# First batch element of a two-layer transformer kernel: the stacked queries in two buffers, three of four row tiles by DMA, and another order of the expert weights' loads and splits

## The diff under test

The query stack becomes two buffers, `q_head` (tile 0) and `q_rest` (tiles 1 to 3), each with its own scratch in DRAM. For element 0 TensorE makes only tile 0, in four quarters; `q_rest` goes through DRAM, in three writes and three reads. The load of w3 is issued after those writes have landed, that of w1 after the reads have. GpSimd makes each low part one instruction per expert, and starts each weight's lows only after a certain tile's maxima have been split. Element 0's row-maximum parts, transposes, exact units (eight instead of six) and value steps (three instead of one) stand elsewhere in the order of the maxima, the filler matmuls are 30 instead of 60, and w2, `f2` and the next `x` are loaded after the last maxima. Elements 1 to 3 write and read their query stack in two pieces, and their maxima go in as two sets of three small DMAs.

```diff
-ROW_BANKS = (7, 4, 4, 5)
+ROW_BANKS = (4, 7, 4, 5)
...
-STACK_FIRST = [("k", 0, 0), ("k", 0, 1)] + [("q", t, half) for t in range(NT) for half in range(2)]
-SIN_STACK, ROW_STACK, HI_STACK = 3, 5, (5, 5, 5, 6)
+STACK_FIRST = [("k", 0), ("k", 1)] + [("q", n) for n in range(4)]
+STACK_BANKS = (4, 6, 4, 5, 6, 7)
+O_FIRST = (9, 11, 15)
+EARLY_UNITS = 8
...
-N_HOLD = 60
+N_HOLD = 30
...
-        qstack = sb("qstack", [P, NH, S], BF16)
+        q_head = sb("q_head", [P, NH, P], BF16)
+        q_rest = sb("q_rest", [P, NH, S - P], BF16)
...
+        def q_tile(t):
+
+            return q_head[:] if t == 0 else q_rest[:, :, (t - 1) * P:t * P]
...
+                for scr, stack in zip(q_scr, q_stacks):
+                    for c in range(PARTS):
+                        sp.dma_start(stack[PARTS * HD * c:PARTS * HD * (c + 1)].rearrange("p h n -> p (h n)"),
+                                     scr.rearrange("a d h n -> (a d) (h n)")).then_inc(qk_in, 16)
...
+                sp.wait_ge(act_mrow, 1 * b + NT)
+                for n, stack in enumerate(q_stacks):
                     for a in range(PARTS):
-                        sp.dma_start(qstack[ROWS + a:ROWS + a + 1],
-                                     mparts[NH * a:NH * (a + 1), :]).then_inc(m_in, 16)
+                        sp.dma_start(stack[ROWS + a:ROWS + a + 1],
+                                     mparts[NH * a:NH * (a + 1), Q_COLS[n]]).then_inc(m_in[n], 16)
+
+            def restack_max_first(t):
+                sp.wait_ge(act_mrow, t + 1)
+                for a in range(PARTS):
+                    sp.dma_start(q_tile(t)[ROWS + a:ROWS + a + 1],
+                                 mparts[NH * a:NH * (a + 1), t * P:(t + 1) * P]).then_inc(m_first[t], 16)
...
+            for a in range(PARTS):
+                if a < PARTS - 1:
+                    sp.wait_ge(act_part, 2 * a + 1)
+                else:
+                    sp.wait_ge(dve_qk, 1)
+                sp.dma_start(q_scr[1][a].rearrange("d h n -> h d n"), qparts[:, a, Q_COLS[1]]).then_inc(q_late_out, 16)
+            sp.wait_ge(q_late_out, 16 * PARTS)
+            sp.wait_ge(w_zero, 2)
+            sp.wait_ge(w_cleared, 1)
+            for c in range(PARTS):
+                sp.dma_start(q_rest[PARTS * HD * c:PARTS * HD * (c + 1)].rearrange("p h n -> p (h n)"),
+                             q_scr[1].rearrange("a d h n -> (a d) (h n)")).then_inc(q_late_in, 16)
+            for t in range(NT):
+                restack_max_first(t)
+            load_x(1)
...
-            sp.wait_ge(w_up_in[0], 16)
-            sp.wait_ge(w_up_in[1], 16)
...
-            gp.memset(qstack[64:P, NH // 2:NH].rearrange("p h n -> p (h n)").bitcast(FP32), 0.0).then_inc(w_zero, 1)
+            gp.memset(q_head[64:P].rearrange("p h n -> p (h n)").bitcast(FP32), 0.0)
+            gp.memset(q_rest[64:P, NH // 2:NH].rearrange("p h n -> p (h n)").bitcast(FP32), 0.0).then_inc(w_zero, 1)
             pool.wait_ge(w_zero, 1)
             gp.memset(kstack[ROWS:ROWS + PARTS].rearrange("p h n -> p (h n)").bitcast(FP32),
                       TWO_ONES).then_inc(w_zero, 1)
             pool.wait_ge(w_zero, 2)
-            pool.wait_ge(w_first, 16 * N_FIRST)
-            pool.wait_ge(w_v, 32)
+            pool.wait_ge(w_out, 32)
             for w in (1, 0):
+                if w == 1:
+                    pool.wait_ge(q_late_out, 16 * PARTS)
+                else:
+                    residual_x(0)
+                    pool.wait_ge(q_late_in, 16 * PARTS)
                 gp.dma_start(stage[:, w], (w1, w3)[w][0:E].rearrange("e d n -> d e n")).then_inc(w_up_in[w], 16)
-            pool.wait_ge(w_in, 16 * N_SMALL)
-            residual_x(0)
 
             for n, (w, part) in enumerate(((1, 0), (1, 1), (0, 0), (0, 1))):
                 pool.wait_ge(w_hi, n + 1)
-                gp.tensor_tensor(up_parts(up_lo[w])[part], staged[w][part], up_parts(up_hi[w])[part].bitcast(FP32),
-                                 ALU.subtract).then_inc(w_lo, 1)
+                if part == 0:
+                    pool.wait_ge(dve_mrow, 1 + n // 2)
+                low, raw, high = up_parts(up_lo[w])[part], staged[w][part], up_parts(up_hi[w])[part].bitcast(FP32)
+                for e in range(low.shape[1]):
+                    last = gp.tensor_tensor(low[:, e], raw[:, e], high[:, e], ALU.subtract)
+                last.then_inc(w_lo, 1)
             pool.wait_ge(w_hi, 5)
+            pool.wait_ge(dve_mrow, 3)
             gp.tensor_tensor(f1_lo[:], f1[:], f1_hi[:].bitcast(FP32), ALU.subtract).then_inc(w_lo, 1)
...
-            for n, (which, t, half) in enumerate(STACK_FIRST):
-                pair = (4, 6)[n % 2]
...
-                    dst = qstack[0:TERMS * HD, NH // 2 * half:NH // 2 * (half + 1), t * P:(t + 1) * P]
-                    made = ps[0:TERMS * HD, pair:pair + 2, :].rearrange("p a (h n) -> p (a h) n", n=P)
+                    dst = q_head[0:TERMS * HD, G * part_of:G * (part_of + 1), :]
+                    made = ps[0:TERMS * HD, STACK_BANKS[n], :].rearrange("p (h n) -> p h n", n=P)
                 sc.activation(dst, made, ACT.Copy).then_inc(act_stack, 1)
-                if n == SIN_STACK:
+            for n, (w, piece) in enumerate(highs):
+                if n == 1:
+                    max_rows(0, 0)
+                if n == 2:
                     act.wait_ge(w_dve, W_TURNS)
                     sc.activation(th[:, 4:6, :], th[:, 2:4, :], ACT.Sin, scale=TURN).then_inc(w_act, 1)
                     load_table(ACT.Exp, 1)
-                for i, (w, piece) in enumerate(highs):
-                    if HI_STACK[i] == n:
-                        act.wait_ge(w_up_in[w], 16)
-                        sc.activation(up_parts(up_hi[w])[piece], staged[w][piece], ACT.Copy).then_inc(w_hi, 1)
-                if n == ROW_STACK:
-                    max_rows(0, 0)
-            max_rows(0, 1)
-            act.wait_ge(w_in, 16 * N_SMALL)
+                act.wait_ge(w_up_in[w], 16)
+                sc.activation(up_parts(up_hi[w])[piece], staged[w][piece], ACT.Copy).then_inc(w_hi, 1)
+            act.wait_ge(w_f1, 16)
             sc.activation(f1_hi[:], f1[:], ACT.Copy).then_inc(w_hi, 1)
...
                     exps(b, n)
+                    if first(b) and n == 0:
+                        max_rows(b, 1)
                     if first(b) and n == 2:
                         max_rows(b, 2)
-                    if first(b) and n == 7:
+                    if first(b) and n == EARLY_UNITS:
                         max_rows(b, 3)
...
                 if which == "k":
                     for i in range(2):
                         for a in range(PARTS):
...
+                    for i in range(G):
                         for a in range(PARTS):
-                            last = mm(ps[0:TERMS * HD, pair + i // 4, cols(i % 4)], sel_q[:, a, NH // 2 * half + i, :],
-                                      qparts[:, a, cols(t)], start=(a == 0), stop=(a == PARTS - 1))
+                            last = mm(ps[0:TERMS * HD, STACK_BANKS[n], cols(i)], sel_q[:, a, G * part_of + i, :],
+                                      qparts[:, a, 0:P], start=(a == 0), stop=(a == PARTS - 1))
...
-                        pe.wait_ge(act_stack, ROW_STACK + 1)
-                    elif t == 1:
-                        pe.wait_ge(act_stack, len(STACK_FIRST) - 1)
+                    if t < 2:
+                        pe.wait_ge(act_stack, len(STACK_FIRST))
                     elif t == 2:
                         pe.wait_ge(act_mrow, 2)
                     elif t == 3:
-                        pe.wait_ge(act_exp, FIRST_UNIT[2])
+                        pe.wait_ge(act_exp, EARLY_UNITS)
...
                     if n == 0:
                         pe.wait_ge(act_stack, len(STACK_FIRST))
-                    elif n < FIRST_UNIT[2]:
+                    elif n < EARLY_UNITS:
                         pe.wait_ge(act_exp, n)
-                    elif n < FIRST_UNIT[2] + 2:
+                    elif n < EARLY_UNITS + 2:
                         pe.wait_ge(dve_max, NG)
...
             def first_tiles():
 
-                for n in range(4):
+                for n in range(5):
                     stack_first(n)
+                pe.wait_ge(dve_part, 3)
                 pe.wait_ge(act_stack, 4)
-                for j in TILE_GROUPS[0]:
+                scores_for_max(0, TILE_GROUPS[0][0])
+                stack_first(5)
+                pe.wait_ge(act_stack, 6)
+                scores_for_max(0, TILE_GROUPS[0][1])
+                pe.wait_ge(q_late_in, 16 * PARTS)
+                for k, j in enumerate(TILE_GROUPS[1]):
                     scores_for_max(0, j)
-                for n in (4, 5):
-                    stack_first(n)
-                pe.wait_ge(act_stack, 6)
-                for j in TILE_GROUPS[1]:
-                    scores_for_max(0, j)
-                transpose_max(0, 0)
-                for n in (6, 7, 8):
-                    stack_first(n)
-                pe.wait_ge(act_stack, 8)
```

(156 more changed lines are left out.)

16 lines of the change are left out of this document (5 added, 11 removed).

## The computation

```
...
    attn_logits = jnp.einsum('bghnd,bmhd->bghnm', q, k)
    causal = jnp.tril(jnp.ones((n, n), dtype=bool))
    attn_logits = jnp.where(causal[None, None, None, :, :], attn_logits, NEG_INF)
    attn = jax.nn.softmax(attn_logits, axis=-1)
    out = jnp.einsum('bghnm,bmhd->bghnd', attn, v)
...
x = _layernorm(x + _L0_attn_ref(x, ...), axis=-1)
x = _layernorm(x + _L0_ffn_ref(x, ...), axis=-1)
x = _layernorm(x + _L1_attn_ref(x, ...), axis=-1)
x = _layernorm(x + _L1_ffn_ref(x, ...), axis=-1)
```

## Where the time went without the edit

| | |
|---|---|
| time, median of 3 runs | 540.97 us (540.84 to 544.09) |
| the profiled execution's own time | 539.63 us |
| its span | 537.9 us |
| mean granted TensorE clock | 0.99 |
| TensorE matmul busy | 490.9 us (91%) |
| VectorE busy | 365.0 us (68%) |
| ScalarE busy | 249.9 us (46%) |
| GpSimd busy | 81.8 us (15%) |
| chain that ended last | PE 66%, DVE 19%, ACT 7%, issue 4%, POOL 3%, DMA 1% |

### One profiled run, no edit

The page is one execution under the profiler, slowest core; times in us unless marked ns, Lnnn a source line. Parts: engine busy times, 40 slices in busy tenths (PEclk is TensorE's granted clock), DMA queues, the critical chain, the costliest instruction groups (busy, mean ns, idle before and its releaser), DMA issues.

```text
span 537.9 us, 8582 instructions
## 1 busy us (share of the span) xinstructions
PE 490.9 (91%) x3333; PEld 363.9 (68%) x3341; DVE 365.0 (68%) x897; ACT 249.9 (46%) x405; POOL 81.8 (15%) x110
## 2 busy tenths in 40 slices
PE   7986897999999988999999989999999979989975
PEld 4773234888984446888874457879864477879865
DVE  5378855657985676848975586758965567553577
ACT  3573475442018756731027756640037736630364
POOL 7064042000002321000002220000002220000111
PEclk9988999999999999999999989999999999999999
DMA  2630000610000005001000005000000000000000
GB/s 86 256 100 3 2 2 13 134 21 1 1 5 1 0 14 125 12 0 41 1 5 1 0 24 125 1 19 2 1 5 1 0 2 1 1 19 1 2 1 20
DMA packets 13264, 14.11 MB, mean 26 GB/s; under 512 B 2481, under 2 KB 12152, under 8 KB 13008
## 3 DMA queue, kind: packets, MB, share of 16 engines
q1 hardware_dynamic: 12680, 10.68, 8.0%
q0 software_dynamic: 544, 2.88, 1.4%
HBM read 10.84 MB, written 2.52 MB: 25 GB/s over the span
## 4 chain that ended last, share of the span: by engine, by line
PE 66%; DVE 19%; ACT 7%; issue 4%; POOL 3%; DMA 1%; SPq 0%; POOLq 0%; DVEq 0%; ACTq 0%
PE ps L1159 11%; DVE negmax L1544 7%; PE ps L949 7%; PE ps L951 7%; PE ps L950 7%; PE ps L1093 6%; PE ps L1067 5%; PE ps L995 4%; ACT hidT L704 3%; PE ps L991 2%; PE ps L1251 2%; PE ps L1225 2%; POOL ln_s L583 1%; DVE nparts L1555 1%; PE ps L1018 1%
## 5 line engine op out<-in xcount | busy, mean ns | idle before, releaser
L1544 DVE TENSOR_REDUCE negmax<-ps 128x2 f32<-128x768 f32 (+3 forms) x88 | 97.9, 1126 | 21.1 <-PE ps L995 19.3
L704 ACT ACTIVATE hidT<-ps 128x1024 f32<-128x1024 f32 x80 | 79.0, 1030 | 50.6 <-PE ps L1067 50.4
L1159 PE MATMUL ps<-down,hidT 128*128 128x128 f32 x768 | 98.5, 276 | 1.6 <-DVE hidT L1652 1.6
L1159 PEld LDWEIGHTS ps<-down,hidT 128*128 128x128 f32 x768 | 94.8, 191 | 3.3 <-DVE hidT L1652 2.0
L1652 DVE TENSOR_TENSOR hidT<-silu,ps 128x512 f32<-128x512 f32 x88 | 59.5, 685 | 43.2 <-PE ps L951 30.4
L735 ACT ACTIVATE silu<-ps 128x512 f32<-128x512 f32 x88 | 52.1, 598 | 48.8 <-PE ps L951 48.6
L583 POOL TENSOR_TENSOR ln_s<-ln_s,power 128x1 f32<-128x1 f32 (+2 forms) x33 | 23.8, 721 | 326.1 <-DVE ln_s L1491 249.7
L949 PE MATMUL ps<-x_hi,up_hi 128*128 128x512 f32 x176 | 70.9, 403 | 0.0
L951 PE MATMUL ps<-x_hi,up_lo 128*128 128x512 f32 x176 | 69.0, 392 | 0.0
L950 PE MATMUL ps<-x_lo,up_hi 128*128 128x512 f32 x176 | 68.8, 391 | 0.0
L995 PE MATMUL ps<-kstack,qstack 96*128 96x128 bf16 (+3 forms) x256 | 57.6, 306 | 4.0 <-DVE hidT L1652 2.6
(11 more groups left out here) (252 smaller groups left out, 738.2 us busy)
## 6 DMA issues: line engine op xcount, KB each, us to landing
qstack<-q_scr SPq DMA_DIRECT2D x9, 384.0 KB
hidT<-in_L_ffn_w POOLq DMA_DIRECT2D x2, 1408.0 KB, 11.6
down<-in_L_ffn_w SPq DMA_DIRECT2D x4, 320.0 KB, 3.8
q_scr<-qparts SPq DMA_DIRECT2D x9, 128.0 KB
xin<-in_L_attn_x SPq DMA_DIRECT2D x4, 256.0 KB, 4.6
kstack<-k_scr SPq DMA_DIRECT2D x27, 32.0 KB
out<-y SPq DMA_DIRECT2D x3, 256.0 KB, 2.3
f<-in_L_ffn_W SPq DMA_DIRECT2D x2, 256.0 KB, 8.9
```

The costliest lines, as they stand in the source:

```text
L704: sc.activation(probs[:, slot(n), :].rearrange("p (a n) -> p a n", a=2), ps[:, pair:pair + 2, :], ACT.Exp, scale=SCALE0).then_inc(act_exp, 1)
L1159: last = mm(ps[:, DOWN_BANKS[t], cols(e)], hidT[:, EXPERT_TILES[e][j], cols(t)], down[:, e * (FULL + 1) + j, :], start=(e == 0 and j == 0) ...
L1544: ve.tensor_reduce(negmax[:, qt, h0:h0 + 2 * hn].rearrange("p (a h) -> p a h", a=2), ps[:, pair:pair + 2, 0:hn * n].rearrange("p a (h n) - ...
```

## Timing with the edit

The edit saved 1.3% of the run time.

The changed kernel takes 532.41 us (median of 4 runs, 531.07 to 534.94) against 540.90 us of the kernel before (538.09 to 544.09): a ratio of 0.9872, 95% interval 0.9833 to 0.9911, so 1.3% faster. The forecast was 530 us, in 523 to 537.

A forecast was written before the change was run, and what follows sets the result against it. Element 0 before its experts is bound by VectorE's serial pass over 22 groups of maxima. 9 us gained at the maxima and about 3 us after, less 1 us for TensorE's clock, net 11 us: 541 becomes 530 us, range 523 to 537.

The forecast's parts named there:

- the largest hole: Element 0, VectorE's split of tile 1's maxima: one 16-column cast takes 5.51 us inside GpSimd's 12.52 us of lows.
- the step that failed: Element 0, last maxima to last value step: 19.7 us before, about 3 us less with two exact units and value steps fewer.
- The size of the stall: VectorE's pass over element 0's maxima: gated and cut lows should leave 1 to 2 us of stalls.
- The start of tile 1: Element 0: writes landed by about 17 us, reads 5 us plus latency, more beside w3; maxima of tile 1 from 27 us.
- the reason given: Element 0: tile 1 waits for a DRAM round trip, its reads about 0.9 MB at 188 GB/s while w3 is in flight.
- The end of the maxima: Element 0, VectorE: 27 + 24 + 2 + 2 gives 55 us instead of 64.2, 9 us gained.
- The 2 us set aside for late weights: Element 0, during the maxima: 2 us where the first exponentials queue behind late weights.
- the 2 us for stalls: Element 0, VectorE's pass over the maxima: 2 us of stalls added to the 24 us the pass needs.
- The clock: Element 0, TensorE: 1 us set against the gain for half clock, which sparse stretches already show (0.51).
- Elements 1 to 3: Later elements: bound by TensorE, they keep their time; their smaller DMAs have slack.
- The way to a slower end: Element 0: DRAM trip collides with w3, lands near 35 us; w1 after 45, exponentials held, clock halves; about 547 us.

The follow-up runs named there:

- a kernel with the same code up to there: Changed kernel with tile 1's attention outputs of element 0 transposed one exact unit sooner (10) and normalized tiles 0 and 1 one unit later (13): 530.42 us, ratio 0.9821.

## Afterwards

### Why the prediction was right in its range and wrong in a step

**The main cause was named and is shown.** VectorE's small instructions no longer stand until a long GpSimd instruction ends. The forecast put the largest hole in VectorE's pass over the row maxima into one cast of 16 columns, part of the split of tile 1's maxima, that took 5.51 us while GpSimd made the low parts of the expert weights ("the lows"). In the kernel before each of the four small VectorE instructions of that split ends within 0.04 us of the end of a GpSimd instruction. With the lows cut into pieces of 1.5 us and a wait for the splits put ahead of each weight's, and nothing else changed, the kernel took 532.7 us against 540.6; the whole change took 532.4 us (against 540.9 us); the whole change without the cut and the wait took 538.6 us. So the lows are worth 7.9 us alone and 6.2 us inside the change, and all the rest (two buffers, DRAM route, new order, staggered loads) 2.0 us alone and 0.3 us with the lows cut, which is less than the runs can tell from nothing.

That the rest is worth so little in time is not because it wins nothing. With the lows cut in both, the last maxima end at 52.62 us in the changed kernel and at 57.91 us in the kernel before, 5.3 us apart, but the experts of element 0 start at 86.6 and 87.1 us: the step that failed, below, takes most of it back.

The Trainium skill, "SBUF — State Buffer", section "Who interferes with whom", says that a cast in a two-port mode, and a VectorE instruction with two SBUF inputs beside a GpSimd one that reads SBUF, wait for the whole of the other instruction. This case's traces agree: casts and subtractions of 16 columns waited up to 5.5 us. It says as well that on trn2 reductions never wait for GpSimd, and here they took 1.23 us with and without one beside them.

**The size of the stall.** Forecast: 1 to 2 us of it left. In the changed kernel's profile the split took 35.69 - 34.47 = 1.2 us. In other executions of cut lows it took 3.4 and 4.3 us, as each small instruction can meet a piece of 1.5 us: which it is depends on phase. In these three executions the sixteen pieces follow each other without a gap, so the wait ahead of the second weight's lows held nothing back, and it is the cut that shortened the stall. Only in the kernel with both weights loaded at once did the wait hold back the second weight's lows, for 5.39 us, and there the split of tile 1 took 0.8 us.

**The start of tile 1.** Forecast 27 us, measured 26.91 us. But not for the reason given, the queries' trip through DRAM. GpSimd's wait for the queries and TensorE's for tile 0's last scores, changed kernel:

```profile
23.17 0.77 POOL L643 DMA_DIRECT2D hidT<-in_L_ffn_w  x1 [4.66 <-DMA q_rest<-q_scr]
```

```profile
23.83 0.39 PE L1035 MATMUL ps<-future_h,ident_h 128*128 128x512 bf16 x1 [0.69 <-ACT q_head L845]
```

The queries were in at 23.2 us, and tile 0's own last scores started on TensorE only at 23.83 us, behind ScalarE's copy of the last quarter of the stack. The DRAM trip was off the path, because the loads were staggered: with both weights in flight at once the queries came near 30.4 us and the kernel took 536.0 us.

**The end of the maxima.** Forecast 55 us, measured 52.62 us. The 2 us set aside for late weights did not come, and of the 2 us for stalls 0.4 us did. Part of that is luck: from the first maxima of tile 1 to the last it took 25.7 us here, against 28 us forecast, but 31.1 us in the profiled execution of a kernel with the same code up to there (24.73 to 55.83 us), where the split took 4.3 us and the granted clock was 0.60 and 0.71 in the two stretches of 10 us from 30 us, against 0.66 and 1.00.

**The step that failed: after the last maxima.** The forecast took the 19.7 us from the last maxima to the last value step of the kernel before and subtracted 3 us for two exact units and two value steps done earlier. It was 76.54 - 52.62 = 23.9 us, 4.2 us more than before instead of 3 us less. There are two errors in it.

First, a new wait. Timelines of TensorE and GpSimd in the changed kernel:

```profile
64.34 0.69 PE L1147 MATMUL ps<-ident,attn 128*128 128x128 f32 x2 [3.61 <-DVE attn L1557]
```

```profile
62.87 1.08 POOL L611 TENSOR_SCALAR_AFFINE_SELECT hidT<-hidT 128x1024 f32<-128x1024 f32 x1
```

TensorE works in program order and has the transpose of the normalized tiles 0 and 1 ("z") behind exact unit 12. Their chain (transpose of the attention output, division, statistics, power on GpSimd, scaling on VectorE) now starts at unit 9 and 11 instead of 7 and 9, so it is not done: TensorE stands 3.61 us. The scaling itself, two instructions, took 1.51 us instead of 0.60 us: the first of them ended at 64.04 us, where the mask on GpSimd, at 62.87 us, ended at 63.95 us. After the wait TensorE ran at half clock, its lower level of 1.2 GHz. Stretches of 2 us of the changed kernel (busy time of PE, PEld, DVE, ACT, POOL, then the granted clock, DMA share, GB/s):

```profile
62.00:64.00 2.00, 0.00 (x0) 0.00 (x0) 1.22 (x2) 0.00 (x0) 1.94 (x3) 1.00 1.07 299
64.00:66.00 2.00, 1.66 (x8) 0.76 (x12) 1.01 (x7) 0.08 (x1) 0.00 (x0) 0.59 1.14 291
66.00:68.00 2.00, 2.00 (x10) 0.21 (x6) 0.11 (x1) 1.40 (x2) 0.97 (x2) 0.55 0.22 52
```

With the output of tile 1 transposed one unit sooner and z one unit later, the wait was gone, the granted clock was 1.00 from 60 to 70 us, and the stretch took 19.6 us, 4.3 us less; the whole took 530.4 us. The kernel before with the lows cut, where z also stands behind unit 12 but its chain starts at units 7 and 9, took 19.7 us for the stretch.

Second, the 3 us were never there: also without the wait it is 19.6 us. That two exact units fewer are left was counted in the program's order, not in time. Timeline of ScalarE in the changed kernel, the seventh exponential, and in the kernel before, the seventh and eighth:

```profile
52.49 1.02 ACT L748 ACTIVATE hidT<-ps 128x1024 f32<-128x1024 f32 x1 [0.77 <-PE ps L1107]
```

```profile
64.96 1.94 ACT L704 ACTIVATE hidT<-ps 128x1024 f32<-128x1024 f32 x2 [2.80 <-PE ps L1067]
```

At the end of the maxima (52.62 and 64.19 us) six exponentials were done in both kernels, so 14 of 20 were left in both: the two added units stand in TensorE's order behind the scores of the last group of maxima. Of the two added value steps one was done by then, and the other started 0.24 us before the end; that they shortened nothing is what the 19.6 us show.

**The clock.** Set against it was 1 us in all. The granted clock was 0.66 from 30 to 40 us (before: 0.83), where VectorE was busy 8.6 of the 10 us, and 0.59 and 0.55 from 64 to 68 us (before: 1.00), where TensorE had just stood. What either cost by itself is not separated.

**Elements 1 to 3.** Forecast unchanged; from element 0's first expert matmul to the end it was 445.0 and 444.6 us.

**The sum.** 9 us at the maxima and 3 us after, less 1 us, made 11 us. The profiled executions give 11.6 us, minus 4.2 us, minus 0.7 us between the last value step and the experts (where the granted clock fell to 0.50 from 82 to 84 us), minus 0.4 us: 6.3 us of span; the medians are 8.5 us apart. That the forecast of 530 us is only 2.4 us off is in part luck: in the profiled executions the gain at the maxima was 2.6 us more than forecast and the stretch behind them 7.2 us worse (6.2 us with the 1 us set against it for the clock), so that their 6.3 us fall 4.7 us short of the 11. The way to a slower end (the queries landing near 35 us) did not happen.

### What to carry to other kernels

Before reordering a stage, look for tiny VectorE instructions with absurd durations, and compare their ends with those of GpSimd's long ones: cutting two GpSimd instructions of 5.6 us each into pieces of 1.5 us, with a wait for the small ones that held nothing back in the trace, was worth 7.9 us with seven new lines. When one stage is moved forward, move with it the waits that its in-order engine has further on: here a fixed place in TensorE's order, harmless before, took back 4.2 of 11.6 us. And count what is left at a point by the trace's time and not by the program's order.

### What was not expected of the hardware

Three writes of 0.1 MB each were issued at 10.5, 12.6 and 13.4 us, on another queue than the two weight loads of 1.4 MB. With the weights issued from 11.8 us on, the queue waited 9.0 us for the writes, against 1.5 us with the weights held back; the last two writes took 8.4 us to land instead of 2.1 us, the first 3.9 us instead of 3.4 us. A short transfer with a waiter should be landed before a long one is issued.
